# Tokens sent to the experts in two parts, and expert tiles fetched by indirect DMA

**Profile.** How to read it: one execution, slowest core, us unless ns; L and a number is a source line. 1 busy time by engine, 2 the same in 40 slices (tenths; PEclk the granted TensorE clock), 3 DMA queues, 4 the chain that set the end, 5 groups by cost and what they waited for, 6 DMA issues and landing times.

```text
span 774.2 us, 8347 instructions
## 1 busy us (share of the span) xinstructions
PE 589.7 (76%) x2190; PEld 329.8 (43%) x2190; DVE 445.2 (58%) x672; ACT 254.4 (33%) x521; POOL 356.7 (46%) x355
## 2 busy tenths in 40 slices
PE   3851657675698856769288389946999999999992
PEld 2520325432243622227133065543666566666651
DVE  4248779998799986999979847301222222222220
ACT  0356474335644346332343221102222222222220
POOL 3118678565945546556545503770332332332331
PEclk9965766887699987998699689977999999999997
DMA  5035899324051430515200039821232232223221
GB/s 143 2 95 114 202 300 272 84 70 95 13 110 54 109 63 4 108 55 134 84 0 1 0 129 377 297 105 61 42 48 50 41 47 50 42 45 52 42 42 23
DMA packets 44016, 69.74 MB, mean 90 GB/s; under 512 B 6245, under 2 KB 31590, under 8 KB 43584
## 3 DMA queue, kind: packets, MB, share of 16 engines
q1 hardware_dynamic: 33566, 57.85, 27.8%
q0 software_dynamic: 8624, 10.36, 8.2%
q10 hardware_dynamic: 1778, 0.96, 0.5%
HBM read 35.35 MB, written 17.85 MB: 69 GB/s over the span
## 4 chain that ended last, share of the span: by engine, by line
PE 48%; DVE 19%; issue 16%; POOL 8%; ACT 4%; DMA 3%; DVEq 1%; SPq 1%; POOLq 0%; ACTq 0%
PE psum L885 18%; PE psum L904 8%; DVE ring L1180 5%; DVE ring L1168 5%; PE psum L856 4%; POOL sorted_x L679 4%; PE psum L721 3%; PE psum L786 2%; DVE gated L1306 2%; PE psum L894 2%; DVE tanh_h L1299 2%; POOL ring L626 2%; PE psum L846 2%; PE psum L824 1%; DMA sorted_x<-x_all,slot 1%
## 5 line engine op out<-in xcount | busy, mean ns | idle before, releaser
L626 POOL TENSOR_TENSOR ring<-ring,bc 128x512 f32<-128x512 f32 (+1 forms) x144 | 196.0, 1367 | 134.9 <-DVE ring L1180 116.7
L1180 DVE TENSOR_TENSOR_SCAN ring<-psum,after_image,ring 128x512 f32<-128x512 f32 x128 | 163.1, 1275 | 7.1 <-ACT psum L963 6.6
L963 ACT ACTIVATE psum<-repeated,a_neg 128x512 f32<-128x512 f32 (+1 forms) x160 | 99.1, 627 | 162.0 <-DVE ring L1180 161.8
L608 POOL DMA_INDIRECT out<-ry,aim x39 | 61.2, 1569 | 162.9 <-ACT ry L1103 150.7
L1168 DVE TENSOR_TENSOR ring<-repeated,bc 128x512 f32<-128x512 f32 x128 | 109.4, 854 | 11.9 <-DVE gated L1306 7.3
L1386 DVE TENSOR_TENSOR rgate<-rsilu,psum 128x512 f32<-128x512 f32 x39 | 26.8, 688 | 128.7 <-PE psum L885 128.7
L721 PE MATMUL psum<-ring,red 128*32 128x512 f32 (+1 forms) x320 | 51.1, 711 | 55.9 <-POOL ring L626 55.7
L885 PE MATMUL psum<-w1r,xgT 128*128 x156 | 75.3, 606 | 1.8 <-issue 1.5
L904 PE MATMUL psum<-w2r,rgT 128*128 x312 | 73.9, 380 | 1.5 <-DVE rgT L1390 1.5
L846 PE MATMUL psum<-x2T,w1s 128*128 128x512 f32 (+1 forms) x160 | 71.4, 572 | 4.4 <-DVE tanh_h L1299 3.6
L846 PE MATMUL psum<-x2T,w3s 128*128 128x512 f32 (+1 forms) x160 | 68.1, 551 | 7.2 <-DVE tanh_h L1299 7.2
(11 more groups left out here) (157 smaller groups left out, 685.0 us busy)
## 6 DMA issues: line engine op xcount, KB each, us to landing
repeated<-steps_in SPq DMA_DIRECT2D x32, 512.0 KB, 8.7
bc<-bc_rows SPq DMA_DIRECT2D x16, 512.0 KB, 4.1
sorted_x<-x_all SPq DMA_DIRECT2D x1, 5418.0 KB, 28.1
xg<-sorted_x SPq DMA_DIRECT2D x40, 129.0 KB, 2.5
w1r<-in_w SPq DMA_DIRECT2D x8, 512.0 KB, 7.6
w3r<-in_w SPq DMA_DIRECT2D x8, 512.0 KB, 10.7
w2r<-in_w SPq DMA_DIRECT2D x8, 512.0 KB, 11.6
out<-h_all SPq DMA_DIRECT2D x4, 512.0 KB
```

The lines of the kernel that those rows point to most:

```text
L608: pool.indirect_dma_start(a["out"], bass.IndirectOffsetOnAxis(ap=aim[:, j:j + 1], axis=0), ry[:, j % 2, :], None, bounds_check=TOKENS + SP ...
L626: nc.gpsimd.tensor_tensor(r, r, c, ALU.mult).then_inc(hc_ready, 1)
L963: ins = nc.scalar.activation(out, src, ACT.Exp, scale=a_neg[:, h, j, q:q + 1])
L1180: v.tensor_tensor_scan(r, decay[i % 2][:, 0:len(js) * WIDTH[s]], r, start, ALU.mult, ALU.add).then_inc(state_ready, 1)
```

**Old kernel.**

| what | us |
|---|---|
| median of 3 (lowest, highest) | 776.91 (774.77, 779.16) |
| the profiled execution: its time, its span | 775.97, 774.2 |
| last scan operation on VectorE ends | 441.5 |
| last yT (VectorE) starts | 446.1 |
| logits of the last segment on TensorE | 460.8 |
| one operation of `choose` (128 x 144) | 0.3 |
| one of the routing's 1 x 336 operations | 0.49 |
| one product of the shared down (8 matmuls at full clock) | 3.6 to 3.7 |
| 39 expert tiles, first up matmul to last down matmul | 228.4, or 5.86 each |
| TensorE's busy share from 560 to 750 us | 100%, granted clock 1.00 |

**Computes.**

```python
logits = xf @ router_w.T + expert_bias            # xf: 2196 tokens x 256
rw, sel = top_k(logits, 2); rw = softmax(rw)
for i in range(2):
    shared += ffn(xf, sw1[i], sw2[i], sw3[i])     # silu(x w1') * (x w3') w2', hidden 512
for e in range(8):
    acc += combine[:, e] * ffn(xf, w1[e], w2[e], w3[e])
out = x + shared + acc
```

**Change tried.** The choice, the ranks and the scatter are done in two parts: part 0 is the first 14 token tiles (images and three texts), part 1 the four tiles of the last text. Each part has a fixed region of `sorted_x`, without padding between experts; both of a token's rows are scattered with both gates and its first expert in them, so that a row needs no rewriting between the two. A tile of an expert takes its rows from part 0 and then from part 1 by a computed list of rows (`fetch`), gathered by an indirect DMA that GpSimd issues into one of three buffers; rows past the end come from 128 blank rows, which alone are written in advance. VectorE picks the gate of each row. Two of the four down products of the fourth segment, and the first choice, are placed at the end of the last scan, and the first tile's transpose ahead of the last down product.

```diff
+PARTS = ((0, NT - KT), (NT - KT, NT))
+PART_ROW = (0, TOPK * (TOKENS - TXT))
-AFTER = [("ytrans", 4), ("norm2", 1), ("down", 2), ("norm2", 1), ("second", 6), ("choose", 1), ("down", 2),
-         ("route", 1), ("hidden", 8), ("down_last", 4)]
+AFTER = [("ytrans", 4), ("norm2", 1), ("rank0", 1), ("down", 2), ("norm2", 1), ("second", 6), ("choose1", 1), ("hidden", 2),
+         ("rank1", 1), ("hidden", 6), ("tables", 1), ("down_last", 3), ("first_tile", 1), ("down_last", 1)]
+    beside[NSTEP].append(("down", last - 1, 0))
+    beside[NSTEP + 1].append(("choose", 0))
+    beside[NSTEP + 3].append(("down", last - 1, 1))
...
 # SyncE
-                    sp.dma_start(sorted_x.rearrange("(j p) d -> p j d", p=P),
-                                 blank.unsqueeze(1).to_broadcast([P, RT, DR])).then_inc(zero_out, 16)
+                    sp.dma_start(sorted_x[BLANKS:BLANKS + P, :], blank).then_inc(zero_out, 16)
...
-            load(0)
-            load(1)
             store(last)
-            routed_tiles(sp, load_next)
 # GpSimd
+                elif x[0] == "rank":
+                    part = x[1]
+                    pool.wait_ge(slots_ready, part + 1)
+                    if part == 0:
+                        pool.wait_ge(zero_out, 32)
+                    for t in range(*PARTS[part]):
+                        n = PROWS if t < IT else P
+                        for k in range(TOPK):
+                            pool.indirect_dma_start(
+                                sorted_x, bass.IndirectOffsetOnAxis(ap=slot[k][0:n, t:t + 1], axis=0),
+                                x2_all[0:n, t, :], None).then_inc(scattered[part], 16)
...
+            pool.wait_ge(experts_ready, 1)
+            pe_has_read(pool, ("up3", SEGS - 1, NSH * KH - 1))
+            pool.wait_ge(gated_ready, SEGS * NSH * KH)
+            for part, (t0, t1) in enumerate(PARTS):
+                pool.wait_ge(scattered[part], 16 * TOPK * (t1 - t0))
+            def fetch_tile(j):
+                if j >= 3:
+                    pool.wait_ge(xgt_full, j - 2)
+                    pool.wait_ge(share_ready, j - 2)
+                    pool.wait_ge(aim_ready, j - 2)
+                pool.indirect_dma_start(
+                    xg[:, j % 3, :], None, sorted_x, bass.IndirectOffsetOnAxis(ap=fetch[:, j:j + 1], axis=0),
+                    bounds_check=BLANKS + P - 1, oob_is_err=False).then_inc(xg_in[j % 3], 16)
+            fetch_tile(0)
+            fetch_tile(1)
             pool.wait_ge(h_out, 16 * 2 * B)
             def tile(j):
-                pool.wait_ge(xg_in[j % 2], 16 * (j // 2 + 1))
-                nc.gpsimd.tensor_copy(share[:, j:j + 1], xg[:, j % 2, D + 1:DR])
-                nc.gpsimd.tensor_copy(aim[:, j:j + 1], xg[:, j % 2, D:D + 1]).then_inc(aim_ready, 1)
+                pool.wait_ge(xg_in[j % 3], 16 * (j // 3 + 1))
+                nc.gpsimd.tensor_copy(aim[:, j:j + 1], xg[:, j % 3, D:D + 1]).then_inc(aim_ready, 1)
+                if j + 2 < RT:
+                    fetch_tile(j + 2)
                 if j:
                     put(j - 1)
 # TensorE
+                elif kind == "first_tile":
+                    pe.wait_ge(experts_ready, 1)
+                    xtrans(0)
+                elif kind == "rank":
+                    ...
+                    f = enter(x)
+                    pe.wait_ge(both_ready, part + 1)
+                    nc.tensor.matmul(f[:, 0:c], before_me[:, :], m, start=True, stop=True)
+                    leave(x, nc.tensor.matmul(f[:, c:2 * c], ones[:, :], m, start=True, stop=True))
 # VectorE
-            def choose():
+            def choose(part):                  # the same operations on the part's columns
...
+            def place_rows(x):                 # gates, columns 256 to 259 of x2_all, counts, sums, slots of one part
+                dve.wait_ge(gap_exp, part + 1)
...
+                last.then_inc(slots_ready, 1)
+            def find_rows():                   # tiles of each expert, row list of each tile
+                start0, end0 = upto[0][:, :, 0], upto[0][:, :, NT - KT]
+                start1, end1 = upto[1][:, :, 0], upto[1][:, :, KT]
...                                             # some 30 operations, most of them linked
+                v.tensor_copy(fetch[:, :], row_of[:, :])
...
+                v.tensor_copy(tile_count[:, :], eend[0:1, E - 1:E]).then_inc(experts_ready, 1)
 # VectorE, each expert tile, behind the copy of rgT
+                dve.wait_ge(xg_in[j % 3], 16 * (j // 3 + 1))
+                code = tile_code[:, j:j + 1]
+                row = xg[:, j % 3, D:DR]
+                v.scalar_tensor_tensor(share[:, 0, j:j + 1], row[:, 3:4], code, row[:, 1:2], ALU.is_equal, ALU.mult)
+                link(v.scalar_tensor_tensor(share[:, 1, j:j + 1], row[:, 3:4], code, row[:, 2:3], ALU.not_equal, ALU.mult))
+                v.tensor_tensor(share[:, 0, j:j + 1], share[:, 0, j:j + 1], share[:, 1, j:j + 1],
+                                ALU.add).then_inc(share_ready, 1)
```

More of the change, by code:

```diff
@@ L36 @@
 DIMS = (256, 64, 16)
-DR = D + 2
+DR = D + 4
 SPARE = P
@@ L54 @@
 WIDTH = [WI] + [TXT] * B
+PARTS = ((0, NT - KT), (NT - KT, NT))
+PART_ROW = (0, TOPK * (TOKENS - TXT))
+BLANKS = TOPK * TOKENS
 NJ, NQ = 4, 4
@@ L177, in schedule @@
         "second": [("x2trans", last, k) for k in range(KT)] + [("scores", last), ("logits", last)],
-        "choose": [("choose",)], "route": [("route",)],
-        "down": [("down", last - 1, k) for k in range(KT)],
+        "down": [("down", last - 1, k) for k in range(2, KT)], "first_tile": [("first_tile",)],
+        "rank0": [("rank", 0)], "choose1": [("choose", 1)], "rank1": [("rank", 1)], "tables": [("tables",)],
         "hidden": [("hidden", last, j) for j in range(NSH * KH)],
@@ L185 @@
 ONE_BANK = ("imtrans", "immul", "etrans", "embed", "place", "xtrans", "zproj", "bcproj", "ytrans",
-            "x2trans", "scores", "logits", "down")
+            "x2trans", "scores", "logits", "down", "rank")
 def embed_scan_moe(nc, a):
@@ L231, in embed_scan_moe @@
         logit = sb("logit", [P, NT, E])
-        valid = sb("valid", [P, NT])
+        valid = sb("valid", [P, IT])
         desc = sb("desc", [P, NT, E])
         tile_marks = sb("tile_marks", [P, E, CT])
-        tile_ids = sb("tile_ids", [1, RT, E])
-        keep = sb("keep", [P, E, NT])
+        tile_ids = sb("tile_ids", [P, RT, E])
+        lines = sb("lines", [P, RT])
+        starts = sb("starts", [P, 2, E])
         pick = [sb(f"pick{k}", [P, NT, E]) for k in range(TOPK)]
@@ L239, in embed_scan_moe @@
         both = sb("both", [P, NT, E])
-        counts = sb("counts", [P, E, NT])
-        upto = sb("upto", [P, E, NT])
+        counts = [sb(f"counts{i}", [P, E, t1 - t0 + 1]) for i, (t0, t1) in enumerate(PARTS)]
+        upto = [sb(f"upto{i}", [P, E, t1 - t0 + 1]) for i, (t0, t1) in enumerate(PARTS)]
         over = sb("over", [P, E, CT])
@@ L244, in embed_scan_moe @@
         eend = sb("eend", [P, E])
-        past = sb("past", [1, RT, E])
-        tile_expert_f = sb("tile_expert_f", [1, RT])
+        estart = sb("estart", [P, E])
+        offset = sb("offset", [P, E])
+        tile_code = sb("tile_code", [P, RT])
+        row_of = sb("row_of", [P, RT])
+        row_end = sb("row_end", [P, RT])
+        row_turn = sb("row_turn", [P, RT])
+        turn = sb("turn", [P, E])
+        fetch = sb("fetch", [P, RT], I32)
         tile_expert = sb("tile_expert", [1, RT], I32)
@@ L249, in embed_scan_moe @@
         top = [sb(f"top{k}", [P, NT]) for k in range(TOPK)]
-        first_of = sb("first_of", [P, NT])
+        first_of = [sb(f"first_of{k}", [P, NT]) for k in range(TOPK)]
         slot_f = [sb(f"slot_f{k}", [P, NT]) for k in range(TOPK)]
@@ L315, in embed_scan_moe @@
         BLANK_SEG = 3
+        past = w_emb[:, :, :].rearrange("p a b -> p (a b)")[:, 0:RT * E].rearrange("p (j e) -> p j e", e=E)
+        here = w_emb[:, :, :].rearrange("p a b -> p (a b)")[:, RT * E:2 * RT * E].rearrange("p (j e) -> p j e", e=E)
+        there = w_delta[:, :, :].rearrange("p a b -> p (a b)")[:, 0:RT * E].rearrange("p (j e) -> p j e", e=E)
         istat = sb("istat", [PAIR, 4, 6], where=scan_mem)
@@ L323, in embed_scan_moe @@
         ctx.enter_context(route_mem)
-        xg = sb("xg", [P, 2, DR], where=route_mem)
+        xg = sb("xg", [P, 3, DR], where=route_mem)
         xgT = sb("xgT", [P, 2, KD, P], where=route_mem)
@@ L330, in embed_scan_moe @@
         aim = sb("aim", [P, RT], I32, route_mem)
-        share = sb("share", [P, RT], where=route_mem)
-        used = 2 * DR + 2 * KD * P + 6 * HID + 2 * D + 2 * RT
+        share = sb("share", [P, 2, RT], where=route_mem)
+        used = 3 * DR + 2 * KD * P + 6 * HID + 2 * D + 3 * RT
         shared_size = KD * NSH * HID * 2 + KH * NSH * D + (NSH * KH + KD + 2) * TXT
@@ L337, in embed_scan_moe @@
         w2r = sb("w2r", [P, KH, E, D], where=route_mem)
-        sorted_x = nc.dram_tensor("sorted_x", (RT * P, DR), FP32).ap()
```

(181 more changed lines are left out.)

14 lines of the change are left out of this document (removed).

**Effect.** The kernel now needs 1.3% less time.

The changed kernel takes 765.95 us (765.46 to 766.62), the kernel before 776.68 us in the same comparison: a ratio of 0.987, 95% interval 0.9834 to 0.9907. 767 us were predicted, with 760 to 778 us as the range. The profiled execution took 765.46 us, with a span of 763.7 us.

What follows compares the result with a forecast made beforehand. The prediction took the kernel to be bound by a scatter, landing and tile-load chain that leaves TensorE idle. The first tile 12 us earlier, with about 2 us taken back, gave 777 less 10, 767 us; range 760 to 778 us.

Steps and rivals of the forecast that it cites:

- TensorE idles ahead of the experts: Before the first expert matmul: the scatter chain leaves TensorE idle, 13.9 us in one stretch before the change.
- yT comes about 4 us later: Ahead of the scatter: first-choice operations and a down result on VectorE delay the last yT about 4 us from 446.1 us.
- the first places are ready at about 462 us: Start of the scatter: places of the first token tiles known at about 462 us, an estimate.
- GpSimd then needs 46.4 us for its 36 scatters: Scatter on GpSimd: all 36 issued without a gap in 46.4 us.
- The last scatter lands in 3.0 us: End of the scatter: 3.0 us of landing after the 46.4 us, giving 511.5 us.
- the first tile is fetched in 3.1 us: Indirect fetch after the scatter: 1.0 us issue and about 2.1 us, first tile at 514.5 us, 12 us earlier.
- The last down product: Between the first tile's transpose and first expert matmul: takes back about 2 us.
- The table arithmetic of 11 us: Ahead of the first fetch: about 11 us of table arithmetic beside three down products should hide.
- The expert tiles keep their pace: Expert stage: 39 tiles keep 5.86 us each, since TensorE sets that pace.
- The fear that a store and a fetch on one queue might exceed the 5.86 us of a tile: Expert stage: exceeding the period by 0.6 us loses 23 us, about 790 us; chance of slower by over 0.5%: 0.13.

**Why the prediction was right, and where its terms were off.**

The prediction of 767 us met 765.95 us, and its mechanism is the one that the chip shows. The main cause of the gain is that the scatter of the tokens starts about 16 us earlier: the places of the first 14 of the 18 token tiles are computed while the last segment is still being normalised, so GpSimd issues its first scatter 16.7 us after the start of the last scan operation instead of 33.1 us. With only this undone, so that GpSimd held that scatter until all places were known, the interval was 33.0 us again and the kernel took 779.59 us; with it, 765.95 us; before the change, 776.68 us. That one change carries the whole gain, and the rest of the change is a small loss.

Point by point:

- *TensorE idles ahead of the experts, because the scatter on GpSimd ends last.* It does, before and after: 13.9 us of waiting for the first tile before, 9.2 us after.
- *yT comes about 4 us later, at 450 us, and the first places are ready at about 462 us.* yT started at 451.3 us, 5.2 us later than before, of which 2.0 us were lost ahead of the last scan; the first scatter started at 460.1 us.
- *GpSimd then needs 46.4 us for its 36 scatters.* From the start of the first to the start of the last it took 46.3 us. The Trainium skill, page "DMA: Bandwidth & Descriptors", section "Anatomy of one DMA", calls the generation of descriptors a small part of a DMA's fixed cost of about 2 us and the confirmation of the write most of it. For a single scatter this trace points the same way, with a longer completion: the last one held GpSimd for 0.96 us of the 4.2 us to its landing. In a row of them it is the other way round: a scatter holds GpSimd for 1.02 us on average, 0.30 us of issue follow, 35 such steps make 46.3 us, and the completion is waited for once. The section "Rules for kernel authors" of the same page of the Trainium skill advises to issue a DMA early and wait late. This case agrees: holding the scatter back until all places were known cost 13.6 us.
- *The last scatter lands in 3.0 us, and the first tile is fetched in 3.1 us, so that it is there at 514.5 us.* The landing took 4.2 us and the fetch 3.65 us, and the tile was there at 514.2 us: two terms too small by 1.7 us together, and the start estimated too late by 1.9 us. (The end of the scatter, given as 511.5 us, adds up to 511.4 us.)
- *The last down product, placed between the first tile's transpose and its expert matmuls, takes back 2 us.* The cost was there, and larger. After its wait of 9.2 us TensorE ran that product at a granted clock of 0.56 of 2.4 GHz, mostly the lower of the two levels (1.2 GHz), 6.1 us instead of 3.7 us. The time from the tile's landing to the end of its up matmuls grew by 2.8 us, although these ran at the full clock, 3.45 us instead of 5.2 us. With the product put ahead of the transpose again, the kernel took 761.95 us, 4.0 us less, of which the traces show 2.4 us between the last scan and the end of these up matmuls.
- *The table arithmetic of 11 us hides beside three down products.* It ran from 494.5 to 505.4 us, and the last scatter landed at 510.6 us, so about 5 us were to spare. Two products use that up: with two more down products in the tail the tables were complete at 510.2 us, the first fetch waited 7.8 us for them and no longer for the scatter, and the kernel took 763.9 us.
- *The expert tiles keep their pace.* From the end of the first tile's up matmuls to the last down matmul it took 223.2 us before and 223.1 us after. GpSimd, with a fetch of 1.08 us added to its store of 1.59 us, still waits 2.8 us for a result. The fear that a store and a fetch on one queue might exceed the 5.86 us of a tile and bring the time to 790 us was unfounded: they land in 3.8 and 2.9 us, 6.7 us added up, but the landings overlap.

What the prediction did not have is 2.0 us that the profiled execution lost ahead of the last scan, and 1.0 us that it won behind the last matmul. In stretches the two profiled executions differ by -16.4 us for the start of the scatter, +0.7, +1.45 and +2.8 us up to the end of the first up matmuls, -0.1 us in the expert tiles, +2.0 us ahead and -1.0 us behind, about 10.5 us in all. That the sum came within about 1 us of the measured time is partly luck: the scatter started 1.9 us sooner than estimated and the end was 1.0 us shorter, while the landing and the fetch took 1.7 us more and the stretch with the down product 0.8 us more.

**What to carry to other kernels.**

When one engine issues many small indirect DMAs in a row, take its issue time as the length of the chain and ask only when it can begin: splitting its input so that most of it starts before the last piece is known moves the end by almost as much as the start, here 13.7 us for 14.4 us. Then look at what becomes last behind it, here the row lists on VectorE, which were complete about 5 us before the last scatter landed. And a wait is the place for independent work: the matmul group that was put behind the awaited data instead of ahead of it ran on the critical path, and at a granted clock of 0.56 as well.

**What was not expected of the hardware.**

The stretch ahead of the tail was expected to cost the same in all these kernels, and did not. The first scan operation started at 49.2 us before and at 54.0 us in the changed kernel, and in three variants of it at 53.1 us (the scatter held back), 48.8 us (two down products back in the tail) and 51.2 us (the first tile's transpose behind the last product). Their code up to there is the changed kernel's. Two things are seen in the traces: VectorE waited 1.5 to 3.4 us for one of the first loads, and TensorE ran some of its early products at the lower clock level, as in this stretch of the changed kernel (us, busy us and instructions of PE, PEld, DVE, ACT and POOL, granted clock, DMA share, GB/s):

```profile
36.00:40.00 4.00, 3.77 (x13) 2.91 (x14) 0.00 (x0) 1.38 (x5) 0.00 (x0) 0.50 0.00 0
```

The kernel before had 1.00 there. How much of the difference either accounts for is not shown. Later it went the other way, and the changed kernel regained 3.1 of the 5.1 us that it lay behind between 186 and 224 us, where from 198 to 212 us its granted clock was 0.76 and that of the kernel before 0.53. So a difference of 2 us between two single profiles of this kernel says nothing by itself, and stretches have to be compared from a common event. From the start of the last scan operation to the end of the span the five profiled executions took 332.8 us before, 320.3 us in the changed kernel, and 334.4, 321.2 and 317.7 us in the three variants, in the order above. Counted so, the change is worth 12.5 us in these profiles, the early start of the scatter 14.1 us, and the product's place behind the transpose costs 2.6 us. That the removed 5.4 MB write of blank rows has a part in what sets the early stretch of the kernel before apart is not excluded; it was not tried alone.
